# A four-layer graph network on one core: pass ends run in parts, a product placed first in its accumulators, addresses fetched for two batches at a time

### What is the reference?

```python
h = relu(layernorm(x)); x = x + gcn0(h)      # normalised adjacency, spectral-norm weight, bias
h = relu(layernorm(x)); x = x + relational(h)  # 32 relations, then relu
h = relu(layernorm(x)); x = x + layer2(h)    # edge_val * (h W^T), bias, PReLU
h = relu(layernorm(x)); x = x + gat(silu(ln(gcn(h))))  # GCN, then two-head attention

# relational(h):
agg = segment_sum(h[src] * norm, etype * n_nodes + dst)          # per relation and node
out = einsum("rnd,rdf->nf", agg, W_rel) + h_bias + h @ loop_weight
```

### What does the change do?

The ends of pass zero, pass one, layer two and the GCN run in four parts of 8, 8, 8 and 1 tiles. Statistics come from `bn_stats` and `bn_aggr` on VectorE, and ScalarE normalises tile by tile. TensorE and ScalarE turn each part's rows inside the same stage, and the next stage begins with its products. In pass zero the terms of the node itself and the bias are added to `x` ahead of the loop. In pass one the product with `loop_weight` (and the bias) is made first, kept in `nodes`, and copied into the accumulators of the windows instead of zeros; GpSimd's first four batches no longer wait for the tables. In pass zero `plan_of` loads 22 values in every second batch, instead of 11 in every one. The GCN's loop on TensorE is unrolled.

```diff
-PARTS2 = ((0, 8), (8, 16), (16, 22), (22, NT))
+PARTS = ((0, 8), (8, 16), (16, 24), (24, NT))
+def transposes(nc, pe, h, ident, banks, done, copied, lo=0, hi=NT):
+    for m in range(lo // TB, -(-hi // TB)):
+        if m >= len(banks):
+            pe.wait_ge(copied, m - len(banks) + 1)
         for t in range(TB * m, min(TB * m + TB, NT)):
+            last = nc.tensor.transpose(banks[m % len(banks)][:, t % TB, :], h[:, t, :], ident)
         last.then_inc(done, 1)
+def row_statistics(nc, v, link, x, bn, mv, scale, lo, hi, var_ready):
+    for t in range(lo, hi):
+        ins = nc.vector.bn_stats(bn[:, t, :], x[:, t, :])
+    link(ins)
+    for t in range(lo, hi):
+        ins = nc.vector.bn_aggr(mv[:, t, :], bn[:, t, :])
+    link(ins)
+    nc.vector.tensor_scalar(scale[:, 0, lo:hi], mv[:, lo:hi, 1], EPS, None, ALU.add).then_inc(var_ready, 1)
+def row_scales(nc, v, link, mv, scale, lo, hi, std_ready, nth, scaled):
+    v.wait_ge(std_ready, nth)
+    link(nc.vector.reciprocal(scale[:, 0, lo:hi], scale[:, 0, lo:hi]))
+    nc.vector.scalar_tensor_tensor(scale[:, 1, lo:hi], mv[:, lo:hi, 0], -1.0, scale[:, 0, lo:hi], ALU.mult,
+                                   ALU.mult).then_inc(scaled, 1)
+def roots(nc, act, scale, lo, hi, var_ready, std_ready, nth):
+    act.wait_ge(var_ready, nth)
+    nc.scalar.activation(scale[:, 0, lo:hi], scale[:, 0, lo:hi], ACT.Sqrt).then_inc(std_ready, 1)
+def normalized(nc, act, out, x, function, scale, lo, hi, scaled, nth, normed):
+    act.wait_ge(scaled, nth)
+    for t in range(lo, hi):
+        ins = nc.scalar.activation(out[:, t, :], x[:, t, :], function, bias=scale[:, 1, t:t + 1], scale=scale[:, 0, t:t + 1])
+    ins.then_inc(normed, 1)
...
 # pass zero, VectorE: ahead of the loop, then the end
+            link(nc.vector.tensor_tensor(own[:, :, :], M["nodes"][:, :, :], bcast(M["dinv"][:, :].unsqueeze(2), full), ALU.mult))
+            link(nc.vector.tensor_tensor(x, x, bcast(M["vec"][:, B0, :].unsqueeze(1), full), ALU.add))
+            link(nc.vector.tensor_tensor(x, x, own[:, :, :], ALU.add))
...
-            link(nc.vector.tensor_tensor(xc[:, :, :], agg, M["nodes"][:, :, :], ALU.add))
-            link(nc.vector.tensor_tensor(xc[:, :, :], xc[:, :, :], bcast(M["dinv"][:, :].unsqueeze(2), full), ALU.mult))
-            link(nc.vector.tensor_tensor(xc[:, :, :], xc[:, :, :], bias, ALU.add))
-            link(nc.vector.tensor_tensor(x, xc[:, :, :], x, ALU.add))
-            layer_norm(nc, v, link, M["var_ready"], M["std_ready"], h, x, xc[:, :, :], sq[:, :, :], M["stats"], nth=2)
+            def finish(n):
+                lo, hi = PARTS[n]
+                for t in range(lo, hi):
+                    ins = nc.vector.scalar_tensor_tensor(M["x"][:, t, :], sums[:, t * F:t * F + F], M["dinv"][:, t:t + 1],
+                                                         M["x"][:, t, :], ALU.mult, ALU.add)
+                link(ins)
+                row_statistics(nc, v, link, M["x"], bn, mv, scale, lo, hi, M["var_ready"])
+            finish(0)
+            for n in range(1, len(PARTS)):
+                finish(n)
+                scales(n - 1)
+            scales(len(PARTS) - 1)
...
 # pass zero, TensorE
-            now = plan_of(1, 0, QUAD + GZ)
+            width = QUAD + GZ
+            now = plan_of(1, 0, 2 * width)
             for b in range(BATCHES):
-                tiles, cols = now[0:QUAD], now[QUAD:QUAD + GZ]
+                at = b % 2 * width
+                tiles, cols = now[at:at + QUAD], now[at + QUAD:at + width]
...
-                if b + 2 < BATCHES:
-                    now = plan_of(b + 2, 0, QUAD + GZ)
-                elif b + 1 < BATCHES:
-                    now = [None] * QUAD + list(plan_of(b + 2, QUAD, QUAD + GZ))
+                if b % 2 and b + 3 < BATCHES:
+                    then = plan_of(b + 2, 0, 2 * width)
+                elif b % 2 and b + 1 < BATCHES:
+                    then = list(plan_of(b + 2, 0, width)) + [None] * QUAD + list(plan_of(b + 3, QUAD, width))
                 pe.wait_ge(landed[b % NB], 16 * (GZ - QUAD) * (b // NB + 1))
                 for k in range(QUAD, GZ):
                     ins = scatter(b, k, cols[k])
                 ins.then_inc(summed, 1)
+                if b % 2:
+                    now = then
+            for n, (lo, hi) in enumerate(PARTS):
+                pe.wait_ge(M["normed"], NORM0 + n + 1)
+                transposes(nc, pe, M["h"], M["ident"][:, :], [r_ps], tr_done, tr_copied, lo, hi)
...
 # pass one, TensorE: at the start; at the end
+            pe.wait_ge(loop_in, 16)
+            for t in range(NT):
+                ins = nc.tensor.matmul(banks[:, t * F:t * F + F], M["hT"][:, t, :], loop_w[:, :], start=True, stop=True)
+            ins.then_inc(loops_done, 1)
+            pe.wait_ge(loops_taken, 1)
...
-            pe.wait_ge(loop_in, 16)
-            pe.wait_ge(windows_out, 2 * NT)
-            for t in range(NT):
-                nc.tensor.matmul(banks[:, t * F:t * F + F], M["hT"][:, t, :], loop_w[:, :], start=True, stop=False)
-                ins = nc.tensor.matmul(banks[:, t * F:t * F + F], M["ident"][:, :], agg[:, t * F:t * F + F],
-                                       start=False, stop=True)
-            ins.then_inc(turned, 1)
+            for n, (lo, hi) in enumerate(PARTS):
+                pe.wait_ge(M["normed"], NORM1 + n + 1)
+                transposes(nc, pe, M["h"], M["ident"][:, :], [turn], tr_done, tr_copied, lo, hi)
...
 # layer two, TensorE (the GCN alike, with a wait for `gated`)
-            transposes(nc, pe, M["h"], M["ident"][:, :], tps, tr_done, tr_copied)
-            pe.wait_ge(tr_copied, NTB)
...
+                for n in range(1, len(PARTS)):
+                    if t == PARTS[n][1] - 1:
+                        pe.wait_ge(normed, NORM2 + n)
+                        transposes(nc, pe, M["h"], M["ident"][:, :], tps, tr_done, tr_copied, *PARTS[n - 1])
+            pe.wait_ge(normed, NORM2 + len(PARTS))
+            transposes(nc, pe, M["h"], M["ident"][:, :], tps, tr_done, tr_copied, *PARTS[-1])
```

More of the change, by code:

```diff
@@ L51 @@
 assert DENSE + CELLS <= T
-PARTS2 = ((0, 8), (8, 16), (16, 22), (22, NT))
-ROOTS2, ROOTS3, ROOTS4 = 3, 3 + len(PARTS2), 3 + 2 * len(PARTS2)
-NORM3, NORM4 = len(PARTS2), 2 * len(PARTS2)
-SIG4 = len(PARTS2)
+TB = 4
+NTB = -(-NT // TB)
+PARTS = ((0, 8), (8, 16), (16, 24), (24, NT))
+assert all(lo % TB == 0 for lo, _ in PARTS)
+ROOTS0, ROOTS1, ROOTS2, ROOTS3, ROOTS4 = (1 + n * len(PARTS) for n in range(5))
+NORM0, NORM1, NORM2, NORM3, NORM4 = (n * len(PARTS) for n in range(5))
+SIG4 = len(PARTS)
 def linker(eng, sem, count):
@@ L103, in program @@
              "var_ready": sem("var_ready"), "std_ready": sem("std_ready"), "scaled": sem("scaled"),
-             "normed": sem("normed"), "shifted": sem("shifted"), "sig": sem("sig"), "turned": sem("turned")}
+             "normed": sem("normed"), "shifted": sem("shifted"), "sig": sem("sig")}
         M["x"] = sb("x", [P, NT, F], F32)
@@ L528, in spaces @@
     return sb, ps
[L531 to L539, removed]
+def transposes(nc, pe, h, ident, banks, done, copied, lo=0, hi=NT):
+    for m in range(lo // TB, -(-hi // TB)):
+        if m >= len(banks):
+            pe.wait_ge(copied, m - len(banks) + 1)
         for t in range(TB * m, min(TB * m + TB, NT)):
-            last = nc.tensor.transpose(banks[m % 2][:, t % TB, :], h[:, t, :], ident)
+            last = nc.tensor.transpose(banks[m % len(banks)][:, t % TB, :], h[:, t, :], ident)
@@ L542, in transposes, with transposed_out @@
         last.then_inc(done, 1)
-def transposed_out(nc, act, hT, banks, done, copied):
-    for m in range(NTB):
+def transposed_out(nc, act, hT, banks, done, copied, lo=0, hi=NT):
+    for m in range(lo // TB, -(-hi // TB)):
         n = min(TB, NT - TB * m)
         act.wait_ge(done, m + 1)
-        nc.scalar.activation(hT[:, TB * m:TB * m + n, :], banks[m % 2][:, 0:n, :], ACT.Copy).then_inc(copied, 1)
+        nc.scalar.activation(hT[:, TB * m:TB * m + n, :], banks[m % len(banks)][:, 0:n, :], ACT.Copy).then_inc(copied, 1)
@@ L789, in pass_zero @@
         table = M["all_nodes"][:, :, :].rearrange("p t f -> p (t f)")
-        xc, sq = M["hT"], M["nodes"]
+        own = M["hT"]
+        bn, mv, scale = sb("bn", [P, NT, 6], F32), sb("mv", [P, NT, 2], F32), sb("scale", [P, 2, NT], F32)
         sums = ps("sums", [P, 3584], F32)
@@ L797, in pass_zero @@
         landed = [s(f"landed{b}") for b in range(NB)]
+        tr_done, tr_copied = s("tr_done"), s("tr_copied")
         comp_clear, weights_in, wrel_step = s("comp_clear"), s("weights_in"), s("wrel_step")
@@ L862, in _ @@
             body(LOOPS - 1, True)
-            root_of_variance(nc, act, M["var_ready"], M["std_ready"], M["stats"], 2)
+            for n, (lo, hi) in enumerate(PARTS):
+                roots(nc, act, scale, lo, hi, M["var_ready"], M["std_ready"], ROOTS0 + n + 1)
+                normalized(nc, act, M["h"], M["x"], ACT.Relu, scale, lo, hi, M["scaled"], NORM0 + n + 1, M["normed"])
```

(112 more changed lines are left out.)

2 lines of the change are left out of this document (removed).

### Where does the old version spend its time?

How to read it: one execution, slowest core, us unless ns; L and a number is a source line. 1 busy time by engine, 2 the same in 40 slices (tenths; PEclk the granted TensorE clock), 3 DMA queues, 4 the chain that set the end, 5 groups by cost and what they waited for, 6 DMA issues and landing times. The chain is left out here.

```text
span 4323.1 us, 77693 instructions
## 1 busy us (share of the span) xinstructions
PE 3095.5 (72%) x21250; PEld 2487.7 (58%) x21254; DVE 3110.8 (72%) x10729; ACT 1228.6 (28%) x2498; POOL 2458.5 (57%) x2243
## 2 busy tenths in 40 slices
PE   3544445454367777775977888999999698968885
PEld 2222222222257777774436667777777598957775
DVE  9888888888456667667336678888888522289996
ACT  0000000000001111111320123456667200268888
POOL 1577777777536666663017777777775000038886
PEclk9655555556579999998988899999999799989998
DMA  2000000000162333331652234556666377744432
GB/s 82 3 3 3 3 3 3 3 3 3 45 64 70 70 69 70 69 70 37 274 224 70 78 103 127 142 166 172 182 185 188 115 254 242 233 149 144 160 120 67
DMA packets 469742, 439.62 MB, mean 102 GB/s; under 512 B 160668, under 2 KB 427508, under 8 KB 465391
## 3 DMA queue, kind: packets, MB, share of 16 engines
q1 hardware_dynamic: 403951, 349.89, 26.6%
q0 software_dynamic: 65536, 86.18, 8.8%
HBM read 265.51 MB, written 170.34 MB: 101 GB/s over the span
## 5 line engine op out<-in xcount | busy, mean ns | idle before, releaser
L1136 POOL DMA_INDIRECT p_rows<-nodes,index x784 | 817.3, 1042 | 506.4 <-DMA p_releases<-releases 237.3
L395 POOL DMA_INDIRECT records<-stage,pos x784 | 778.9, 994 | 359.6 <-issue 237.7
L1233 PE MATMUL p_banks<-p_one_src,p_weighted_dst 128*128 128x256 f32 x2240 | 736.2, 423 | 0.0
L503 PE MATMUL rank_ps<-oh_cell,rest 128*128 128x328 bf16 x784 | 349.2, 448 | 502.3 <-DVE lin L438 500.9
L837 POOL DMA_INDIRECT p_fetched<-nodes,p_index x480 | 478.6, 997 | 294.2 <-PE p_sums L952 172.7
L1838 POOL TENSOR_TENSOR hT<-hT,gat_cnt 128x1024 f32<-128x1024 f32 (+2 forms) x88 | 185.8, 2125 | 541.8 <-DVE hT L1733 541.8
L503 PEld LDWEIGHTS rank_ps<-oh_cell,rest 128*128 128x128 bf16 x784 | 103.6, 132 | 639.9 <-issue 572.2
L879 DVE TENSOR_SCALAR p_one_dst<-iota_f,p_stage 128x128 f32<-128x128 f32 x1120 | 301.1, 355 | 217.9 <-PE p_sums L952 217.9
L1160 DVE TENSOR_SCALAR p_one_dst<-iota_f,p_stage 128x128 f32<-128x128 f32 x1120 | 268.1, 284 | 250.7 <-POOLq L1142 89.4
L1238 PEld LDWEIGHTS p_banks<-p_rows,p_weighted_dst 128*128 128x128 f32 x2240 | 344.1, 199 | 128.9 <-issue 102.1
L1238 PE MATMUL p_banks<-p_rows,p_weighted_dst 128*128 x2240 | 364.2, 287 | 60.8 <-issue 59.9
(11 more groups left out here) (349 smaller groups left out, 5852.3 us busy)
## 6 DMA issues: line engine op xcount, KB each, us to landing
nodes<-rt_y SPq DMA_DIRECT2D x25, 2048.0 KB, 6.2
counts<-p_cell SPq DMA_DIRECT2D x325, 128.0 KB
raw<-p_cell SPq DMA_DIRECT2D x325, 128.0 KB
l_adj<-raw SPq DMA_DIRECT2D x13, 3200.0 KB, 12.3
gcn_cnt<-counts SPq DMA_DIRECT2D x12, 3200.0 KB, 11.8
gat_cnt<-counts SPq DMA_DIRECT2D x25, 1280.0 KB, 5.8
pen<-p_pen SPq DMA_DIRECT2D x325, 64.0 KB
p_srcs<-src_rows SPq DMA_DIRECT2D x160, 128.0 KB, 3.1
```

Of the source, the lines that this page charges most:

```text
L395: nc.gpsimd.indirect_dma_start(D["records"][:, :], bass.IndirectOffsetOnAxis(ap=pos[b][:, k:k + 1], axis=0), stage[:, b, k, 0:NR], None).t ...
L503: nc.tensor.matmul(acc[k][:, :], M["rest"][0:P, 0:P], oh[:, (q - 1) % NG, k, :], start=False, stop=True, skip_group_check=True)
L1136: nc.gpsimd.indirect_dma_start(rows[:, k % RING, :], None, D["nodes1"][:, :], bass.IndirectOffsetOnAxis(ap=M["index"][:, k:k + 1], axis=0) ...
L1233: nc.tensor.matmul(banks[:, bass.ds(slots[k] + (SUMS + W), W)], weighted[:, j, k, 0, :], os[:, j, k, :], start=False, stop=True, skip_grou ...
```

### What were the times without the change?

| what | value |
|---|---|
| time, median of 3 runs | 4323.58 us (4319.9 to 4337.24) |
| the profiled execution's own time | 4324.81 us |
| its span | 4323.1 us |
| busy: PE (TensorE matmul) | 3095.5 us, 72% |
| busy: DVE (VectorE) | 3110.8 us, 72% |
| busy: POOL (GpSimd) | 2458.5 us, 57% |
| busy: ACT (ScalarE) | 1228.6 us, 28% |
| granted TensorE clock, mean | 0.849 |
| pass zero, 1177 to 2012 us | PE busy 616.0, DVE 563.4, POOL 478.7 us of 835 |
| layer two, 3447 to 3606 us | PE busy 149.8 of 159 us, DMA 250 GB/s |
| ACT normalising one 128 x 128 tile | 480 ns |
| DVE `bn_aggr` of one tile | 182 ns |

### What happened to the run time?

New time over old: 1.0495, so slower.

The change made the kernel slower: 4537.19 us (median of 4 runs, 4532.44 to 4547.73) against 4324.4 us (also four runs; the 4323.58 us of the table above is the median of three of them), a ratio of 1.0495 (95% interval 1.0482 to 1.0507), or 213 us. The profiled execution's span grew from 4323.1 to 4546.0 us, by 223.

What follows compares the result with a forecast made beforehand. Stages run one after another, each bound by its own limit, TensorE in pass zero. Savings of 50 + 17 + 16 - 9 = 74 us take 4323.6 to 4250 us, range 4205 to 4295.

Steps and rivals of the forecast that it cites:

- The step that failed: Pass zero, TensorE's address fetch: 22 values cost much the same as 11, so 73 us of 146.1 us waiting goes; 50 counted.
- The strongest way to end slower: Pass zero: fetch costs by the value, delaying VectorE and GpSimd; some 50 us more, about 4350 us; slower had chance 0.03.
- What a cheap fetch would have been worth: Loop of pass zero: half of TensorE's wait, 73 us, would go; 50 us counted since VectorE would be late in some batches.
- The end of pass zero in parts: End of pass zero: VectorE's 34.8 us of 48 becomes 21 us in parts, some 5 us of tail remain; 17 us saved.
- The end of pass one: End of pass one: loses the 11 us loop product and starts first parts before the last window; 20 us saved.
- The 4 us: Start of pass one: the loop product made there pays back about 4 of the 20 us saved at its end.
- Layer two and the GCN: Layer two and GCN: transposes inside the full stage and a later GCN third part together give 9 us back.
- the transposes inside full stages: Layer two, where TensorE is full: 25 transposes of 0.23 us inside the stage cost 5.5 us.
- a later third part: GCN: its third part, now eight tiles, ends later, costing about 4 us, though GAT gets its transposes free.
- these other terms: All outside the fetch: 17 us at pass zero's end, 16 at pass one's, less 9 in layer two and the GCN.

### Why was the prediction wrong?

- **The main cause.** The change was forecast to take 74 us off and put 213 us on. The whole loss is the fetch of TensorE's addresses for two batches at a time in the loop of pass zero: with it alone in the kernel before, the time rose from 4329.8 to 4573.0 us; with all of the change but this, it fell to 4303.8 us. The reason is where the fetch begins. The address table has rows of 11 four-byte words. Register loads that began at a multiple of 16 bytes from the table's start took what 0.27 us for each group of four words and each single word left over would give; those that began elsewhere took 0.24 us for every word. The kernel before hit the good position in one batch of four (1.32 us for 11 values, else 2.63 us); the changed kernel, whose 79 loads of 22 values begin at odd rows, never hit it with them: 5.20 us each. With rows of 12 words the same kernel loaded 24 values in 1.62 us and took 4189.4 us, and with the old rows moved by one word, so that every second load began at a multiple of 16 bytes, 4352.1 us.

- **The step that failed: a fetch costs much the same for 22 values as for 11, so half of the 146 us that TensorE waits behind it goes.** A load of 22 values took 5.20 us against 2.63 us for 11, twice as long, and the wait grew to 278.8 us. The step was read from TensorE's idle time alone. The loads have records on the queue of TensorE's sequencer, and the trace of the kernel before held them: 161 loads with a median of 2.63 us, nearly all of 11 values, beside 140 in pass one of 24 values with a median of 1.89 us. More values in less time was the sign that number alone doesn't set the cost, and that the cost is not fixed either. The wait of 1.1 to 1.4 us was only what stood out of a 2.63 us load; the rest lay behind matmuls that had been handed over already.

- **Why the wait grew, though the loads together hardly did.** The 161 loads before add up to 369 us, the 82 after to 415 us, 46 more. But some 1.2 to 2 us of each load pass behind matmuls in flight, and half as many loads hide half as often. A load of 1.32 us left no wait, one of 2.63 us left 1.1 to 1.4 us, one of 5.20 us left 3.2 to 4.0 us. So TensorE's wait went from 146.1 to 278.8 us, up 132.7.

- **A cost that the sum did not hold: the clock.** Behind waits of 3.2 to 4.0 us a part of the matmuls ran at the lower of the two clock levels: in one batch 16 records took 3.62 us instead of 1.95. The loop's granted clock was 0.81 instead of 0.99, and its matmuls were busy 725.9 us instead of 586.5, 139.5 us more. With the fetch of one batch put back the clock returned to 0.99 and the busy time to 586.3 us; with the fetch for two batches at the good position likewise (0.99, 580.5 us). Both terms together, 272 us, are more than the 242.5 us of the loop, because TensorE in turn waited 29 us less for the one-hot matrices that VectorE builds (45.7 to 16.4 us).

- **The strongest way to end slower, that the fetch costs by the value,** named the right direction and the right place. Its price of some 50 us was a fifth of the 242.5 us that it took, since neither the position nor the clock was in it. Nor do its own figures agree: 0.6 us a batch over 160 batches is 96 us; 1.5 us a batch was measured. A chance of 0.03 for slower was too low for a term that held 50 of the 74 us and rested on an assumption.

- **What a cheap fetch would have been worth** was put too low. Of the 73 us only 50 were counted, because VectorE would be late in some batches. With the two-batch fetch in rows of 12 words (loads of 1.62 us) the loop took 656.3 us instead of 767.7, 111 less, and the wait for VectorE's one-hot matrices grew by 13.5 us only, from 45.7 to 59.2.

- **The end of pass zero in parts: 17 us forecast, 10.4 measured.** The figures given for it do not make 17 either: 21 us of VectorE and a tail of 5 against the stretch of 48 us would save 22, and against the 41.4 us behind the last matmul 15. VectorE did fall from 33.9 to 15.8 us of work, but the way through ScalarE and the transposes then set the pace. ScalarE normalises a part, and then waits for one PSUM bank to turn over before it copies, in order, and the next part's square root stands behind these. The timeline of the changed kernel shows VectorE waiting for that root:

```profile
2277.79 0.57 ACT L548 ACTIVATE hT<-p_r_ps 128x512 f32<-128x512 f32 x1
2278.41 0.71 PEld L540 LDWEIGHTS p_r_ps<-ident,h 128*128 128x128 f32 x4 [4.70 <-ACT hT L548]
...
2279.57 0.60 ACT L548 ACTIVATE hT<-p_r_ps 128x512 f32<-128x512 f32 x1 [1.21 <-PE p_r_ps L540]
2280.06 0.20 ACT L572 ACTIVATE p_scale<-p_scale 128x8 f32<-128x8 f32 x1
...
2280.29 0.20 DVE L565 RECIPROCAL p_scale<-p_scale 128x8 f32<-128x8 f32 x1 [4.64 <-ACT p_scale L572]
```

- **The end of pass one: 20 us forecast, 21.6 measured.** The 4 us that the product with `loop_weight` was to cost at the start of pass one were not seen: the stretch from the last start of a relation product to pass one's first matmul was 1.1 us shorter. GpSimd's first fetch of a row, which no longer waits for the tables, began 8.7 us behind the start of that last relation product, where it had been 15.0 us; that this made up for the product was not tried alone. Pass one itself took 6.1 us less; no run took this apart.

- **Layer two and the GCN: 9 us of loss forecast, 11.5 measured, and most of it in another place.** The forecast charged the transposes inside full stages and a later third part. But 8.1 of the 11.5 us stand in the 50 products with the weights at the start of each of the two stages. Before, 25 transposes ran on TensorE straight ahead of them; with the transposes moved into the stage before, the same products ran at the lower clock. The kernel before with the new fetch alone, which kept the transposes there, kept the 11.3 and 12.2 us; no run moved the transposes alone. Layer two's, before and after:

```profile
3445.40:3456.70 11.30, 9.02 (x51) 6.54 (x51) 6.48 (x25) 0.00 (x0) 0.00 (x0) 1.00 1.10 350
...
3653.90:3669.30 15.40, 14.98 (x51) 11.67 (x51) 7.29 (x25) 0.00 (x0) 0.00 (x0) 0.50 1.10 350
```

  The GCN's took 16.2 us at 0.50 instead of 12.2 at 1.00. The products with the counts grew by 8.9 us over both layers, the transposes among them, and the gaps between the stages gave 5.5 us back.

- **The sum of these other terms came out near partly by luck.** Forecast to save 24 us, they saved 26 in the run without the new fetch; but in the two traces the end of pass zero gave 7 us less than forecast, pass one itself gave 6 us that were not forecast, and its start cost nothing instead of 4.

### What carries over to other kernels?

Before a register load is made longer or rarer, read its records on the sequencer's queue, not the engine's idle time: the idle time is only what sticks out. Give the rows of an address table a length that is a multiple of 16 bytes and start the load on it; one word of padding a row was worth 348 us here (4537.2 to 4189.4 us). Whether the fetch for two batches is then still needed was not run: on a multiple of 16 bytes 11 values took 1.32 us and left no wait, so the padding alone, with one fetch a batch, may do as well. And when a wait grows on TensorE, look at the granted clock behind it as well, for it can cost as much as the wait.

### What did the runs show of the hardware?

- A register load from SBUF had two speeds, set by where it began. Off a multiple of 16 bytes from the table's start: 11 values 2.63 us, 22 values 5.20 us, about 0.24 us a word. On it: 4 values 0.52 us, 11 values 1.32 us, 22 values 1.85 us, 24 values 1.62 us. The last three fit 0.27 us for each group of four and for each single word left over (2 + 3, 5 + 2 and 6 + 0 pieces); that the load works in such groups is inferred from this fit. The load of four values, the first in the program, took longer than the fit gives (0.52 us; moved by one word, 1.19). A multiple of 8 was not enough: loads that began 8 bytes off took 2.63 us for 11 values (rows 2, 6, 10 of the kernel before) and 5.2 us for 22 (every second load with the table moved by one word).
- Pass one's 24-value loads took 1.61 us at least but up to 2.46 us in the kernel before; what slowed some of them was not tried.
- In the loop of pass zero, with a wait of 1.1 to 1.4 us in three batches of four the granted clock was 0.99; with one of 3.2 to 4.0 us in every second batch it was 0.81, and with a wait of about 3.9 to 4.0 us in every fourth batch 0.88.
- Layer two's 50 products with the weights ran at a granted clock of 1.00 in 11.3 us straight behind 25 transposes. With the transposes moved away they came behind a stretch of 28.4 us in which TensorE was busy for 7.7, and ran at 0.50 in 15.4 us; in the run with rows of 12 words, whose stretch before them was alike, at 0.77 in 12.8 us.
